# Keeping nine steps of rows on chip between two passes of a graph network, moving a bias addition one pass earlier, and dropping unused matmuls

## The edit

- In pass 3 the rows of the last nine steps (40 to 48) are loaded into the columns of `same` whose masks have been used up. Their x1, h2 and product stay there: they are neither written to DRAM in pass 3 nor read in pass 4.
- `both` becomes two tables, `x1_kept` and `h2_kept`; x1 lies compact on chip. There are four row buffers for loading in pass 3 in place of three.
- The bias `ln_b` is added to x1 by DVE in pass 3 (`bias_rows`, for every step, two steps behind the row's norm) and no longer in pass 4 (`bias`).
- Pass 4 takes its steps in another order, with a kept step first and then about every fifth or sixth. Loads of x1 are issued three ticks behind the others, scale and finish move one step later, stores one tick later, the order within a DVE step changes, and the output has six PSUM banks in place of five.
- Pass 4 has no `warm` matmuls any more.

The diff, cut to its core:

```diff
...
+KEPT = 9
+FIRST_KEPT = STEPS - KEPT
...
-        both = dram("both", (N, 2 * D))
+        x1_kept = dram("x1_kept", (N, D))
+        h2_kept = dram("h2_kept", (N, D))
...
+        of_masks = same[:, :, :].rearrange("p e i -> p (e i)")
+        KEPT_AT = 2 * T * D
...
+        def kept_of(n):
+
+            at = KEPT_AT + (n - FIRST_KEPT) * 3 * T * D
+            return of_masks[:, at:at + 3 * T * D]
...
+        def masks_under(columns):
+
+            return -(-columns // (Q * P))
...
+            def rows_in(n):
+
+                if n >= FIRST_KEPT:
+                    return kept_of(n)[:, 0:2 * T * D]
+                return of_masks[:, 0:2 * T * D] if n % 4 == 3 else in_rows[:, n % 4, :]
+
+            def rows_out(n):
+                return kept_of(n)[:, 2 * T * D:3 * T * D] if n >= FIRST_KEPT else out_rows[:, n % 2, :]
...
                     def load(n):
-                        s = n % 3
-                        if n >= 3:
-                            sp.wait_ge(rows_turned, 2 * (n - 2))
-                            sp.wait_ge(kept[s], arrivals(n - 3, 3))
+                        s = n % 4
+                        if n >= 4:
+                            sp.wait_ge(rows_turned, 2 * (n - 4 + 1))
+                            if n - 4 < FIRST_KEPT:
+                                sp.wait_ge(kept[s], 2 * arrivals(n - 4, 4))
+                        if n >= FIRST_KEPT:
+                            sp.wait_ge(summed, masks_under(KEPT_AT + (n - FIRST_KEPT + 1) * 3 * T * D))
+                        elif n == 3:
+                            sp.wait_ge(summed, masks_under(2 * T * D))
                         for a, b in pieces(n):
-                            sp.dma_start(in_rows[a:b, s, :].rearrange("p (t d) -> p t d", t=T),
+                            sp.dma_start(rows_in(n)[a:b, :].rearrange("p (t d) -> p t d", t=T),
                                          rows_of(second, n, a, b, 0, 2 * D)).then_inc(loaded[s], 16)
 
                     def keep(n):
 
-                        s = n % 3
-                        sp.wait_ge(rows_normed, 2 * (n + 1))
-                        for a, b in pieces(n):
-                            sp.dma_start(rows_of(both, n, a, b, 0, 2 * D),
-                                         in_rows[a:b, s, :].rearrange("p (t d) -> p t d", t=T)).then_inc(kept[s], 16)
+                        s = n % 4
+                        if n < FIRST_KEPT:
+                            sp.wait_ge(rows_biased, n + 1)
+                            for a, b in pieces(n):
+                                sp.dma_start(rows_of(x1_kept, n, a, b), by_tile(rows_in(n)[a:b, 0:T * D], T))\
+                                    .then_inc(kept[s], 16)
+                                sp.dma_start(rows_of(h2_kept, n, a, b), by_tile(rows_in(n)[a:b, T * D:2 * T * D], T))\
+                                    .then_inc(kept[s], 16)
...
+                        if n < FIRST_KEPT:
+                            sp.wait_ge(rows_copied, 2 * (n + 1))
+                            for a, b in pieces(n):
+                                sp.dma_start(rows_of(before, n, a, b), by_tile(rows_out(n)[a:b, :], T))\
+                                    .then_inc(stored[s], 16)
...
                     def add_rows(n):
-                        p, s = lines(n), n % 3
-                        dve.wait_ge(loaded[s], arrivals(n, 3))
-                        v = in_rows[0:p, s, :].rearrange("p (t d) -> p t d", t=T)
-                        nc.vector.tensor_tensor(v[:, :, 0:D], v[:, :, 0:D], v[:, :, D:2 * D],
+                        p, s = lines(n), n % 4
+                        dve.wait_ge(loaded[s], arrivals(n, 4))
+                        v = rows_in(n)[0:p, :].rearrange("p (t d) -> p t d", t=T)
+                        nc.vector.tensor_tensor(by_tile(rows_in(n)[0:p, 0:T * D], T), v[:, :, 0:D], v[:, :, D:2 * D],
                                                 ALU.add).then_inc(rows_added, 1)
+
+                    def bias_rows(n):
+
+                        p = lines(n)
+                        dve.wait_ge(rows_normed, 2 * (n + 1))
+                        x1 = by_tile(rows_in(n)[0:p, 0:T * D], T)
+                        nc.vector.tensor_tensor(x1, x1, per_column(lnb[0:p, :], p, T),
+                                                ALU.add).then_inc(rows_biased, 1)
...
+                    def step(t, new, rows, normed, gated, summing, finished):
                         counted = new is not None or rows is not None
+                        if normed is not None:
+                            bias_rows(normed)
...
-                        step(t, number(t, 0), number(t, ROWS_BEHIND), number(t, 4), number(t, 5), number(t, 6))
+                        step(t, number(t, 0), number(t, ROWS_BEHIND), number(t, ROWS_BEHIND + 2), number(t, 4), number(t, 5),
+                             number(t, 6))
...
-                        if n >= 2 and h == 0:
+                        if 2 <= n < FIRST_KEPT and h == 0:
                             act.wait_ge(stored[s], arrivals(n - 2, 2))
-                        nc.scalar.activation(out_rows[0:p, s, h * H * D:(h + 1) * H * D],
+                        nc.scalar.activation(rows_out(n)[0:p, h * H * D:(h + 1) * H * D],
...
-            of_masks = same[:, :, :].rearrange("p e i -> p (e i)")
-            taken[0] = 0
-            in_rows = piece(of_masks, 4, 2 * T * D)
-            hid_rows = piece(of_masks, 4, T * D)
-            agg_rows = piece(of_masks, 4, T * D)
-            biased_rows = piece(of_masks, 5, T * D)
-            result_rows = piece(of_masks, 4, T * D)
...
-            OUTS = 5
...
+            h2_rows = piece(work, 4, T * D)
+            hid_rows = piece(work, 3, T * D)
+            agg_rows = piece(work, 4, T * D)
+            x1_rows = piece(work, 4, T * D)
+            result_rows = piece(work, 3, T * D)
+            free = [of_masks[:, at:at + T * D] for at in range(KEPT_AT + KEPT * 3 * T * D, EP - T * D + 1, T * D)]
+            results = [result_rows[:, 0, :], result_rows[:, 1, :], result_rows[:, 2, :], free[0]]
+            OUTS = 6
+
+            order, stay, load_next = [], FIRST_KEPT, 0
+            for j in range(STEPS):
+                if j * KEPT % STEPS < KEPT:
+                    order.append(stay)
+                    stay += 1
+                else:
+                    order.append(load_next)
+                    load_next += 1
+            assert stay == STEPS and load_next == FIRST_KEPT
+            places = [j for j in range(STEPS) if order[j] < FIRST_KEPT]
...
+            def h2_of(j):
+                n = order[j]
+                return kept_of(n)[:, T * D:2 * T * D] if n >= FIRST_KEPT else h2_rows[:, number(j) % 4, :]
+
+            def hid_of(j):
+                n = order[j]
+                return kept_of(n)[:, 2 * T * D:3 * T * D] if n >= FIRST_KEPT else hid_rows[:, number(j) % 3, :]
+
+            def x1_of(j):
+                n = order[j]
+                return kept_of(n)[:, 0:T * D] if n >= FIRST_KEPT else x1_rows[:, number(j) % 4, :]
...
-                    def load(n):
-                        s = n % 4
-                        if n >= 4:
-                            sp.wait_ge(turned, 2 * (n - 3))
-                        for a, b in pieces(n):
-                            sp.dma_start(by_tile(hid_rows[a:b, s, :], T), rows_of(before, n, a, b))\
-                                .then_inc(hid_in[s], 16)
+                    def load(j):
+                        n, s = order[j], j % 4
+                        if n < FIRST_KEPT:
+                            i = number(j)
+                            if i >= 3:
+                                sp.wait_ge(turned, 2 * (places[i - 3] + 1))
+                            for a, b in pieces(n):
+                                sp.dma_start(by_tile(hid_rows[a:b, i % 3, :], T), rows_of(before, n, a, b))\
+                                    .then_inc(hid_in[i % 3], 16)
+                        if j >= 4:
+                            sp.wait_ge(added, j - 3)
                         for a, b in pieces(n):
                             sp.dma_start(by_tile(agg_rows[a:b, s, :], T), rows_of(third, n, a, b))\
                                 .then_inc(agg_in[s], 16)
-                        if n >= 4:
-                            sp.wait_ge(biased, n - 3)
-                            sp.wait_ge(product, 2 * (n - 3))
+                        if n < FIRST_KEPT:
+                            if i >= 4:
+                                sp.wait_ge(product, 2 * (places[i - 4] + 1))
+                            for a, b in pieces(n):
+                                sp.dma_start(by_tile(h2_rows[a:b, i % 4, :], T), rows_of(h2_kept, n, a, b))\
+                                    .then_inc(h2_in[i % 4], 16)
+
+                    def load_x1(j):
+                        n = order[j]
+                        if n < FIRST_KEPT:
+                            i = number(j)
+                            if i >= 4:
```

(144 more changed lines are left out.)

62 lines of the change are left out of this document (29 added, 33 removed).

## The computation

```python
h = jnp.maximum(_layernorm(x), 0.0)
x = x + L0(h)                                   # two mean-aggregating convolutions
h = jnp.maximum(_layernorm(x), 0.0)
x = x + L1(h, edge_attr)
# L1(x):
messages = _gelu(edge_input @ mW1 + mb1) @ mW2 + mb2        # edge_input = [x[src], edge_attr]
gates = sigmoid(_gelu(edge_input @ gW1 + gb1) @ gW2 + gb2)
aggregated = segment_sum(messages * gates, dst)
update = _gelu([x, aggregated] @ uW1 + ub1) @ uW2 + ub2
h = x + update
return (h - mu) * rsqrt(var + 1e-05) * ln_g + ln_b
```

## Where the time went without the edit

| | us |
|---|---|
| time before, median of 3 runs (1897.64 to 1908.46) | 1902.16 |
| the profiled execution, its own time | 1898.89 |
| its span in the trace | 1897.3 |

### Its profile

How to read it: one execution, slowest core, us unless ns; L and a number is a source line. 1 busy time by engine, 2 the same in 40 slices (tenths; PEclk the granted TensorE clock), 3 DMA queues, 4 the chain that set the end, 5 groups by cost and what they waited for, 6 DMA issues and landing times. The chain is left out here.

```text
span 1897.3 us, 30588 instructions
## 1 busy us (share of the span) xinstructions
PE 1506.4 (79%) x9094; PEld 1199.2 (63%) x9094; DVE 1109.9 (58%) x4786; ACT 1003.8 (53%) x2550; POOL 1291.2 (68%) x1239
## 2 busy tenths in 40 slices
PE   3778888867669887877765799999889888888885
PEld 1556776746547765655653487777677775666664
DVE  3545777746223323232321787777777765888887
ACT  2556777836322222222221488787777763565564
POOL 5777777777777777777777777777777762333333
PEclk8777989977779888888887899998989998999998
DMA  9999999843289999967662488877777768999993
GB/s 248 266 261 278 272 252 269 232 121 112 80 257 303 307 306 307 295 193 220 197 194 67 148 268 270 270 269 243 264 246 253 240 237 308 325 315 319 325 318 131
DMA packets 371979, 464.20 MB, mean 245 GB/s; under 512 B 258292, under 2 KB 284148, under 8 KB 371752
## 3 DMA queue, kind: packets, MB, share of 16 engines
q1 hardware_dynamic: 326756, 381.60, 65.3%
q0 software_dynamic: 43904, 77.15, 13.9%
q10 hardware_dynamic: 1156, 3.50, 0.6%
HBM read 260.42 MB, written 205.01 MB: 245 GB/s over the span
## 5 line engine op out<-in xcount | busy, mean ns | idle before, releaser
L436 PE MATMUL psum<-ones,ident 128*128 128x512 f32 x468 | 235.0, 646 | 69.7 <-DVE work L1175 25.9
L1552 POOL TENSOR_TENSOR rstd<-var_eps,minus_half 128x8 f32<-128x8 f32 x49 | 111.7, 2279 | 208.8 <-DVE var_eps L1605 208.8
L467 POOL DMA_INDIRECT third<-work,row_i x196 | 199.1, 1016 | 69.7 <-issue 57.0
L462 POOL DMA_INDIRECT work<-first,src_i x196 | 196.2, 1001 | 62.5 <-issue 59.1
L467 POOL DMA_INDIRECT second<-work,half_i x196 | 197.3, 1007 | 59.7 <-issue 58.2
L467 POOL DMA_INDIRECT first<-work,half_i x196 | 195.9, 999 | 59.7 <-issue 58.2
L462 POOL DMA_INDIRECT work<-second,src_i x196 | 194.0, 990 | 62.2 <-issue 58.2
L751 ACT ACTIVATE work<-work,shift,rstd 128x96 f32<-128x96 f32 (+1 forms) x392 | 150.2, 455 | 102.3 <-DVE shift L720 102.2
L455 DVE SCALAR_TENSOR_TENSOR aggs<-follows,aggs,psum 97x128 f32<-97x128 uint8 x585 | 198.4, 339 | 1.7 <-PE psum L822 0.9
L1670 ACT ACTIVATE same<-psum,shift,rstd 128x96 f32<-128x96 f32 (+1 forms) x392 | 132.0, 443 | 124.6 <-DVE shift L1614 124.6
L436 PEld LDWEIGHTS psum<-ones,ident 128*128 128x128 f32 x468 | 92.8, 211 | 163.0 <-issue 113.6
(11 more groups left out here) (128 smaller groups left out, 3753.2 us busy)
## 6 DMA issues: line engine op xcount, KB each, us to landing
work<-in_x SPq DMA_DIRECT2D x96, 384.0 KB
work<-first SPq DMA_DIRECT2D x48, 768.0 KB
work<-second SPq DMA_DIRECT2D x48, 768.0 KB
both<-work SPq DMA_DIRECT2D x48, 768.0 KB
same<-both SPq DMA_DIRECT2D x48, 768.0 KB
first<-fill SPq DMA_DIRECT2D x25, 750.0 KB
second<-fill SPq DMA_DIRECT2D x25, 750.0 KB
third<-zeros SPq DMA_DIRECT2D x25, 750.0 KB
```

Of the source, the lines that this page charges most:

```text
L436: nc.tensor.matmul(by_tile(bank(7, 512)), ident[:, :], ones[:, :].rearrange("p (a i) -> p a i", a=1).broadcast_to([P, Q, P]), start=True, ...
L462: pool.indirect_dma_start(to[:, k, :], None, table, at).then_inc(done, 16)
L467: pool.indirect_dma_start(table, at, of[:, k, :], None).then_inc(done, 16)
L1552: pool.tensor_tensor(rstd2[:, s, :], var_eps2[:, s, :], minus_half[:, :], ALU.pow)\
```

## On the chip

The kernel now needs 1.8% less time.

The changed kernel takes 1868.12 us (median of four runs, 1866.42 to 1869.58) against 1905.18 us for the kernel before, timed beside it on the same chip (four runs, 1897.64 to 1908.46; the median given ahead, 1902.16, was of three of them): a ratio of 0.9822, 95% interval 0.9802 to 0.9842. The spans of the two profiled executions differ by 1897.3 - 1864.8 = 32.5 us.

A forecast was written before the change was run, and what follows sets the result against it. The prediction took DMA alone to bound pass 4 after the change and POOL's indirect transfers to set pass 3. Its terms, -33 - 4 + 5 + 2 = -30 us, gave about 1871 us, range 1848 to 1896.

The forecast's parts named there:

- Two limits side by side in pass 4: Pass 4, steady window: DVE 89% busy and the DMA engines 95% busy at 321 GB/s, both limiting steps of about 6.15 us.
- DVE's step near 4.6 us: Pass 4: without the bias, 0.96 us a step, and the wait for POOL's root, DVE's step falls to near 4.6 us.
- DMA alone is left as the bound: Pass 4: only DMA bounds; the mean step moves 1.75 MB in 5.45 us, giving 33 us back over 49 steps.
- The drain, one DVE step of 4 us deeper but with shorter steps: End of pass 4: one DVE step deeper, about 4 us, but its steps are shorter.
- The unused matmuls: Pass 4: they took 40.1 us of PE over 42 steps; PE not limiting, lower clock without them costs a few us.
- Pass 3 is set by POOL's indirect transfers: Pass 3: POOL's indirect transfers, 118.1 + 112.8 us busy and 69.5 us idle, fill the window of 300 us.
- The added 0.96 us on DVE mostly fits into that slack: Pass 3: DVE, 77% busy, mostly absorbs the added bias in its step of about 10.2 us; 5 us lost.
- the way to a slower kernel that the prediction named: Pass 3: bias waiting for ACT adds 49 us while pass 4 gives 33 back, about 1918 us; slower overall had 0.08.
- The end of pass 3, 4 us shorter: End of pass 3: the nine steps that are not stored shorten it by about 4 us.

## Afterwards

### Why the prediction was right, and where its steps were not

The forecast of 1871 us met the measured 1868 us, inside its range of 1848 to 1896 us. The direction rested on the right mechanism in pass 4. The close total was luck: a gain put some 22 us too small and a loss put some 20 us too small cancelled. (In the arithmetic, 0.65 us over 49 steps is 32 us and not 33, and 30 us off 1902.16 is 1872; neither matters.)

The main cause of the measured outcome is pass 4, which became 53.6 us shorter (322.7 to 269.1 us); pass 3 took 21.5 us of that back (512.7 to 534.2 us). Of the 53.6 us, 48 come from the step, which fell from 6.10 to 5.09 us. Keeping nine steps on chip is what the gain stands on: with no step kept and all else changed, the kernel took 1909.79 us, 0.6% more than the 1897.46 us of the kernel before, timed beside it.

- **Two limits side by side in pass 4: DVE 89% busy, DMA 95%.** Right in that both had to be relieved, but they were not level. In the kernel before DVE alone set the step of 6.10 us: 222.84 us of work and 25.5 us of waiting for a root that POOL computes for the norm make 248 of 250 us. The transfers' limit, with the result buffers that stores must free, lay just below: with DVE relieved and all the bytes, a step took 5.83 us. Undoing either alone gives back more than half of the gain: with the bias in pass 4 again that pass takes 30.4 us more (DVE 97% busy), with no steps kept 38.0 us more (ACT waits 94.5 us in 240 for stores). The three undone parts, with the unused products 10.2 us, add up to 78.6 us, more than 53.6 us; that each limit covers part of the other explains it, but was not tested by undoing two at once. Nor was the new order within DVE's step undone alone, which removed the wait for POOL's root.
- **"DVE's step near 4.6 us".** Right: 4.70 us where nothing else is waited for, and the wait for POOL's root is gone.
- **"DMA alone is left as the bound", 33 us.** This step failed in size. It took 321 GB/s at a 95% busy share for all that DMA can move, so 6.1 us for all the bytes and 5.45 us for those that are left. With DVE relieved all the bytes took 5.83 us; by that, 5.83 x 1.75 / 1.97 = 5.18 us would be left (an estimate), and the steps of the changed kernel take 5.09 us, at 348 GB/s and 96% in 1700 to 1800 us and 333 GB/s over the pass. In the kernel before SP's transfers waited 154 of 250 us for buffers that DVE and PE had still to free; the high busy share was not a ceiling. What is left is a mixture: DVE's 4.70 us for some steps, then waits of up to 5.6 us for a store that must free a result buffer.
- **The drain, one DVE step of 4 us deeper but with shorter steps.** The sum has 2 us lost for it and the lower clock together. It was a gain: from the last addition of a step to the end it went from 1897.3 - 1867.3 = 30.0 us to 1864.8 - 1840.1 = 24.7 us.
- **The unused matmuls: PE is not the limit, and a lower clock without them costs a few us.** PE had room beside them in the kernel before (85% busy in 1700 to 1800 us). At the new pace it has little: with them back PE is 94% busy and pass 4 takes 10.2 us more, for them and the PSUM bank that they need together. The forecast counted nothing for their going but the lower clock, which fell only from 0.98 to 0.93 on average over most of the pass.
- **"Pass 3 is set by POOL's indirect transfers".** Right: POOL's gathers and scatters, busy and idle, grew by 21.6 us, and the pass by 21.5 us.
- **"The added 0.96 us on DVE mostly fits into that slack", 5 us lost.** The step that failed. DVE did have the slack, and it waited for ACT ahead of the bias once, for 0.8 us, so the way to a slower kernel that the prediction named, a bias that ties DVE to ACT, did not happen. But the bias reaches POOL directly. In the changed kernel 35 of the 40 POOL transfers that start while the bias runs are held until about 0.84 us after its end and take over 1.1 us in place of 0.97. Their excess is some 15 us of the 20.9 us by which POOL's busy time grew; the rest came at two older additions of the same kind. With the bias's second operand in PSUM, at the same DVE time, no transfer was held at the bias, pass 3 took 508.3 us and the kernel 1839.36 us. That run also had the bias at a later place in DVE's step; with only the place changed pass 3 took 538.2 us and the kernel 1868.43 us. That the cost is 28.4 us, more than the 21.5 us seen, shows when the bias is taken out of pass 3: 505.8 us. The remaining 7 us is about what the kept steps gave pass 3 (7.6 us, each from one trace).
- **The end of pass 3, 4 us shorter.** The gap between the passes shrank by 1.1 us only. The kept steps did help pass 3, but through POOL's transfers, whose sum, busy and idle, is 546.6 us with them and 554.5 us without.

The Trainium skill, SBUF — State Buffer, section Who interferes with whom, says that a DVE instruction with two SBUF inputs contends with a GpSimd instruction that reads SBUF, and that one with at most one SBUF input, outside the two-port modes, does not. The runs agree: with the bias at the same place in its step, a transfer that starts within it takes 1.53 us on average with both inputs in SBUF and 0.98 us with one of them in PSUM; that what POOL reads there is the list of row indices in SBUF was argued from the code, not shown.

### What to carry to other kernels

Moving work off a busy engine into another stage can cost as much there as it saves, even where that engine has slack: ask which other engine the moved instruction can hold up, and look at that engine's durations, not only its waits. Where GpSimd issues indirect transfers all the time, put one operand of a long DVE addition beside them in PSUM if a bank has columns free; here, with the addition at the same place, that took pass 3 from 538.2 to 508.3 us and the kernel from 1868.43 to 1839.36 us. And a DMA rate at a high busy share is what the rest of the kernel let it move; before it is taken as a limit, look for what the transfers wait for, and for short stretches where they ran faster. Such a stretch is not what a whole pass will keep, though: with DVE relieved and all the bytes, pass 4 moved 327 GB/s where it had moved 319.

### What the runs showed of the hardware that was not expected

- A GpSimd transfer that starts within a DVE addition of two SBUF operands ends 0.82 to 0.87 us after it, as if it began anew there (31 of 31 in the run with the bias at the later place). In the changed kernel 26 of 30 do (1100 to 1500 us); two that start in the addition's last 0.05 us end a little later still, and two that start within 0.03 us of its beginning are not held. One that started up to 0.9 us ahead of the bias kept its 0.97 us (17 in the changed kernel, none over 0.99 us). DVE's addition stays at 0.95 us in nearly all cases, also where the transfer started first; at most it took 1.02 us, with a transfer starting 0.03 us behind it. So only the transfer pays, and only where it starts second.
- The DMA engines' busy share hardly tells how much more they can move. In 1600 to 1840 us of the changed kernel the transfer view gives, in 40 slices of 6 us:

```profile
DMA  9997199999969949999999969998999994999997
GB/s 405 359 357 289 34 323 412 355 278 373 397 201 369 380 135 343 410 376 363 399 379 328 336 253 271 413 406 289 370 389 334 360 359 129 313 390 385 401 402 234
```

Slices of nine tenths or more reach from 271 to 413 GB/s; the kernel before, with a share of 95%, stood between 287 and 349 GB/s in its slices of 6.5 us from 1600 to 1860 us.
